# The first projection of a four-layer graph network in three fp32r passes, with the low parts of the weights in another order

## The edit

The first projection's input and weights get high and low parts, and `project_0` is three passes of fp32r. The layer-1 low parts move from VectorE to GpSimd, after the last quarter of the new low part. The score vectors multiply the columns of a block's own two heads alone (the others hold zeros); their first matmul starts the bank. The mixing loop goes block by block, the row of reciprocal degrees is made before the score vectors, the small tiles of `src_lo` are spread on ScalarE, `cnt_mean` and one part of `wr_low` change places on VectorE, GpSimd makes three of the four parts of `wr_low` instead of two, the first half of attention's output comes one head later, and the high part of the last weights comes before the last tiles of `src_lo`.

```diff
 # GpSimd
+            pool.wait_ge(S["w0_hi"], KT)
+            nc.gpsimd.tensor_tensor(w0_low[:, 3], w0_s[:, 3], w0_high[:, 3].bitcast(F32), ALU.subtract).then_inc(S["w0_last"], 1)
+            pool.wait_ge(S["w0_last"], 1)
+            low_weights(ws_s, w_part, "ws_hi", "ws_lo", KT)
             pool.wait_ge(S["prod2_pe"], 1)
...
-            pool.wait_ge(S["wr_lo"], 2)
-            low_weights(wr_s, wr_part, "wr_hi", "wr_lo", KT, first=2)
+            pool.wait_ge(S["wr_lo"], 1)
+            low_weights(wr_s, wr_part, "wr_hi", "wr_lo", KT, first=1)
 # ScalarE
-                nc.scalar.copy(h0T[:, 2 * j:2 * j + 2, :], halves(4 + j)).then_inc(S["h0T_ok"], 1)
+                nc.scalar.copy(h0T_high[:, 2 * j:2 * j + 2, :], halves(4 + j)).then_inc(S["h0T_ok"], 1)
+            act.wait_ge(S["ld_w0"], 16)
+            for k in range(KT):
+                nc.scalar.copy(w0_high[:, k], w0_s[:, k]).then_inc(S["w0_hi"], 1)
...
-            low_tiles(0, 2)
+            low_tiles(0, 1)
...
+            low_tiles(1, 2)
             act.wait_ge(S["sym_ok"], NT)
...
+            low_tiles(2, 3)
...
-            low_tiles(2, 4)
+            low_tiles(3, 4)
...
-            act.wait_ge(S["srclo_ok"], 4)
-            low_tiles(13, PAIRS)
             act.wait_ge(S["ld_w3"], 16)
             act.wait_ge(S["wx_pe"], NT)
             nc.scalar.copy(w_part[0][:], w3_s[:]).then_inc(S["w3_hi"], 1)
+            act.wait_ge(S["srclo_ok"], 4)
+            low_tiles(13, PAIRS)
 # VectorE
-            low_scores(0, 3)
+            for j in range(2):
+                dve.wait_ge(S["h0T_ok"], j + 1)
+                nc.vector.tensor_tensor(h0T_low[:, 2 * j:2 * j + 2, :], halves(4 + j), h0T_high[:, 2 * j:2 * j + 2, :].bitcast(F32),
+                                        ALU.subtract).then_inc(S["h0T_lo"], 1)
+            def low_first(a, b):
+                for k in range(a, b):
+                    dve.wait_ge(S["w0_hi"], k + 1)
+                    nc.vector.tensor_tensor(w0_low[:, k], w0_s[:, k], w0_high[:, k].bitcast(F32), ALU.subtract).then_inc(S["w0_lo"], 1)
+            low_first(0, 2)
...
-            low_scores(3, KT)
+            low_first(2, 3)
...
-            low_self(0, 1)
+            dve.wait_ge(S["rdegb_pe"], 1)
+            dve.wait_ge(S["cnt_act"], NT)
+            nc.vector.tensor_tensor(cnt_mean[:], cnt[:], bank[1][:, 0:N].unsqueeze(1).broadcast_to([P, NT, N]), ALU.mult
+                                    ).then_inc(S["cntmean_ok"], 1)
...
-            low_self(1, 2)
-            dve.wait_ge(S["rdegb_pe"], 1)
-            dve.wait_ge(S["cnt_act"], NT)
-            nc.vector.tensor_tensor(cnt_mean[:], cnt[:], bank[1][:, 0:N].unsqueeze(1).broadcast_to([P, NT, N]), ALU.mult
-                                    ).then_inc(S["cntmean_ok"], 1)
+            low_self(0, 1)
             dve.wait_ge(S["tuT_ok"], 1)
...
-                if h in (5, 6):
-                    attention_out(0, h - 5)
+                if h > 5:
+                    attention_out(0, h - 6)
 # TensorE
+                for k in range(KT):
+                    last = nc.tensor.matmul(bank[6 + t][:], h0T_part[x_part][:, k, t * P:(t + 1) * P], w0_part[part][:, k, :],
+                                            start=(k + i == 0), stop=(k == KT - 1 and i == 2))
...
-                        last = nc.tensor.matmul(bank[3][:, k * SW:(k + 1) * SW], wsT_s[:, n, k * P:(k + 1) * P], a_s[:, n, :],
-                                                start=(k + n == 0), stop=(n == KT - 1), skip_group_check=True)
+                        last = nc.tensor.matmul(own_heads(bank[3][:, k * SW:(k + 1) * SW], n), wsT_s[:, n, k * P:(k + 1) * P],
+                                                own_heads(a_s[:, n, :], n), start=(k + n == 0), stop=True, skip_group_check=True)
...
-            for t in range(NT):
-                for k in range(NT):
-                    if t == 0:
-                        pe.wait_ge(S["hwb_ok"], k + 1)
+            for k in range(NT):
+                pe.wait_ge(S["hwb_ok"], k + 1)
+                for t in range(NT):
                     last = nc.tensor.matmul(bank[MIX + t][:], poly2[:, k, t * P:(t + 1) * P], hwb[:, k, :], start=(k == 0), stop=(k == NT - 1))
```

More of the change, by code:

```diff
@@ L85, in gnn_program @@
         with ExitStack() as head:
-            sb("under_w_l0", [P, 6, D], stack=head)
+            sb("under_w_l0", [P, 4, D], stack=head)
+            h0T_high = sb("h0T_high", [P, KT, N], F32R, stack=head)
             cube_part = [sb(f"cube_{part}", [P, NT, N], F32R, stack=head) for part in ("high", "low")]
@@ L113, in gnn_program @@
         dst_hot = sb("dst_hot", [P, PAIRS, N, 2], BF16)
+        with ExitStack() as front:
+            sb("under_src_lo", [P, 4, N, 2], FP16, stack=front)
+            h0T_low = sb("h0T_low", [P, KT, N], F32R, stack=front)
+            w0_low = sb("w0_low", [P, KT, D], F32R, stack=front)
         src_lo = sb("src_lo", [P, PAIRS, N, 2], FP16)
@@ L131, in gnn_program @@
         w_part = [sb(f"w_{part}", [P, KT, D], F32R) for part in ("high", "low")]
+        with ExitStack() as front:
+            w0_high = sb("w0_high", [P, KT, D], F32R, stack=front)
         xT_part = [sb(f"xT_{part}", [P, KT, N], F32R) for part in ("high", "low")]
         THREE = ((0, 0), (0, 1), (1, 0))
+        THREE_LATE = ((0, 0), (1, 0), (0, 1))
         rows_s = sb("rows_s", [P, rows.shape[1]])
@@ L150, in gnn_program @@
         warm = sb("warm", [P, 1])
-        h0T = prod_s[:, 0:2, :].rearrange("p a (b n) -> p (a b) n", b=2)
+        h0T_part, w0_part = (h0T_high, h0T_low), (w0_high, w0_low)
         wsT_s = probs[:, 4:8].rearrange("p h t n -> p h (t n)")
@@ L226, in gnn_program @@
                      "h0T_pe", "hw_pe", "hwb_ok", "mix_pe", "mixrelu_ok", "sum0_ok", "nmean0_ok",
-                     "sq0_ok", "v_pe", "vb_pe", "vb_ok", "h0T_ok", "h1T_pe", "h1T_hi", "h1T_lo", "ws_hi", "ws_lo", "wr_hi", "wr_lo",
+                     "sq0_ok", "v_pe", "vb_ok", "h0T_ok", "h0T_lo", "w0_hi", "w0_lo", "w0_last", "h1T_pe", "h1T_hi", "h1T_lo", "ws_hi", "ws_lo", "wr_hi", "wr_lo",
                      "w3_hi", "w3_lo", "v_hi", "v_lo", "tu_pe", "tu_ok", "tuT_pe", "tuT_ok", "tuT_lo",
@@ L291, in _, with low_weights @@
             pool.wait_ge(S["ones_ok"], 1)
+            def low_weights(raw, part, high_ok, low_ok, steps=1, first=0):
+                for k in range(first, KT):
+                    pool.wait_ge(S[high_ok], min(k + 1, steps))
+                    nc.gpsimd.tensor_tensor(part[1][:, k], raw[:, k], part[0][:, k].bitcast(F32), ALU.subtract).then_inc(S[low_ok], 1)
+                    pool.wait_ge(S[low_ok], k + 1)
+            pool.wait_ge(S["w0_hi"], KT)
+            nc.gpsimd.tensor_tensor(w0_low[:, 3], w0_s[:, 3], w0_high[:, 3].bitcast(F32), ALU.subtract).then_inc(S["w0_last"], 1)
+            pool.wait_ge(S["w0_last"], 1)
+            low_weights(ws_s, w_part, "ws_hi", "ws_lo", KT)
             pool.wait_ge(S["prod2_pe"], 1)
@@ L298, in _ @@
             pool.wait_ge(S["mask_ok"], 1)
[L300 to L304, removed]
             def scaled_part(out, hot, factor, name, c):
@@ L597, in _ @@
                     nc.vector.tensor_scalar(ew_exp[:].bitcast(I32), ew[:].bitcast(I32), EXPONENT, None, ALU.bitwise_and).then_inc(S["bits_ok"], 1)
-            def low_scores(a, b):
+            for j in range(2):
[3 more added lines that the diff above has]
+            def low_first(a, b):
                 for k in range(a, b):
-                    dve.wait_ge(S["ws_hi"], k + 1)
-                    nc.vector.tensor_tensor(w_part[1][:, k], ws_s[:, k], w_part[0][:, k].bitcast(F32), ALU.subtract).then_inc(S["ws_lo"], 1)
-            low_scores(0, 3)
+                    dve.wait_ge(S["w0_hi"], k + 1)
+                    nc.vector.tensor_tensor(w0_low[:, k], w0_s[:, k], w0_high[:, k].bitcast(F32), ALU.subtract).then_inc(S["w0_lo"], 1)
+            low_first(0, 2)
             for t in range(NT):
@@ L894, in transpose_h, with project_0, own_heads @@
                             last.then_inc(S[name], 1)
[L896 to L902, removed]
+            def project_0(t, i):
+                x_part, part = THREE_LATE[i]
+                if part == 0:
+                    pe.wait_ge(S["w0_hi"], KT)
+                else:
+                    pe.wait_ge(S["w0_lo"], KT - 1)
+                    pe.wait_ge(S["w0_last"], 1)
+                pe.wait_ge(S[("h0T_ok", "h0T_lo")[x_part]], 2)
+                for k in range(KT):
+                    last = nc.tensor.matmul(bank[6 + t][:], h0T_part[x_part][:, k, t * P:(t + 1) * P], w0_part[part][:, k, :],
+                                            start=(k + i == 0), stop=(k == KT - 1 and i == 2))
+                if i == 2:
                     last.then_inc(S["hw_pe"], 1)
+            def own_heads(row, n):
+                return row.rearrange("p (c h) -> p c h", h=H)[:, :, 2 * n:2 * n + 2]
             def score_vectors(a, b):
@@ L911, in score_vectors @@
                     for n in range(KT):
```

(40 more changed lines are left out.)

## What the kernel has to compute

```python
h = relu(layernorm(x))
x = x + relu(out0)          # layer 0: out0 = sum_i dw[i] * adj^i @ (h @ W0 + b0), adj from the edge list
h = relu(layernorm(x))
x = x + gat(h)              # layer 1, 8 heads of 64: Wx = h @ Ws[h] + Wb[h]; scores Wx[dst].a1 + Wx[src].a2 + ab,
                            #   leaky relu, softmax over the edges of a target, weighted sum of Wx[src]
h = relu(layernorm(x))
x = x + sage(h)             # layer 2: mean of neighbours @ Wl.T + bl + h @ Wr.T, relu, normalised over the nodes
h = relu(layernorm(x))
x = x + (weighted_adj @ h) @ W3.T   # layer 3, one weight per edge
```

## The kernel as it stood

| what | value |
|---|---|
| time, median of 3 runs | 107.66 us (107.61 to 107.72) |
| the profiled execution | 107.74 us, its span 106.0 us |
| PE busy | 95.8 us (90%) |
| DVE busy | 81.9 us (77%) |
| ACT busy | 60.8 us (57%) |
| POOL busy | 46.5 us (44%) |
| granted TensorE clock, mean | 0.984 of full |
| chain that ended last | PE 40%, DVE 34%, ACT 10%, POOL 7%, issue 4% |

### Profiler output for the unedited kernel

The page is one execution under the profiler, slowest core; times in us unless marked ns, Lnnn a source line. Parts: engine busy times, 40 slices in busy tenths (PEclk is TensorE's granted clock), DMA queues, the critical chain, the costliest instruction groups (busy, mean ns, idle before and its releaser), DMA issues.

```text
span 106.0 us, 1858 instructions
## 1 busy us (share of the span) xinstructions
PE 95.8 (90%) x662; PEld 76.3 (72%) x663; DVE 81.9 (77%) x202; ACT 60.8 (57%) x135; POOL 46.5 (44%) x47
## 2 busy tenths in 40 slices
PE   5999999899999989896999899999999738979990
PEld 2378673652499957685999789999999416769890
DVE  3799988999765988999989699579758988942241
ACT  3858907678279635999993069835973114723100
POOL 6008995007005999999998000891049500000000
PEclk9999999999999999999999999999999996799999
DMA  2999999950000000000000000000000000000013
GB/s 64 306 343 414 357 388 385 382 206 6 3 0 0 0 6 0 0 0 0 0 0 6 0 0 0 0 6 0 3 3 0 0 0 6 0 0 0 0 66 132
DMA packets 5001, 8.17 MB, mean 77 GB/s; under 512 B 1152, under 2 KB 1408, under 8 KB 4992
## 3 DMA queue, kind: packets, MB, share of 16 engines
q1 hardware_dynamic: 4704, 7.53, 20.0%
q10 hardware_dynamic: 288, 0.52, 1.4%
HBM read 7.53 MB, written 0.52 MB: 76 GB/s over the span
## 4 chain that ended last, share of the span: by engine, by line
PE 40%; DVE 34%; ACT 10%; POOL 7%; issue 4%; DMA 2%; DVEq 0%; ACTq 0%; POOLq 0%
PE bank L880 13%; POOL ew_hi L275 7%; PE bank L956 6%; PE bank L1128 5%; ACT src_lo L376 4%; DVE prod L709 4%; PE bank L1064 4%; PE bank L912 3%; PE bank L991 3%; DVE l_normed L808 3%; DVE dst_hot L559 2%; DMA edges_i<-in_edges 2%; DVE src_hot L559 2%; DVE top L716 2%; DVE bn_sh L806 2%
## 5 line engine op out<-in xcount | busy, mean ns | idle before, releaser
L880 PE MATMUL bank<-src_hot,dst_hot 128*128 128x256 f16 x68 | 17.5, 292 | 0.0
L880 PE MATMUL bank<-src_lo,dst_hot 128*128 128x256 f16 x68 | 17.4, 291 | 0.0
L376 ACT ACTIVATE src_lo<-src_hot,ew_lo 128x256 f16<-128x256 f16 x16 | 7.3, 566 | 5.8 <-POOL ew_scale L281 3.2
L309 POOL TENSOR_TENSOR dst_hot<-dst_hot,ew_scale 128x512 bf16<-128x512 bf16 x6 | 6.6, 1104 | 7.4 <-DVE h L539 7.0
L275 POOL CAST ew_hi<-ew_man 128x34 f16<-128x34 f32 x1 | 7.2, 7153 | 5.9 <-DVE ew_exp L597 5.9
L303 POOL TENSOR_TENSOR wl_low<-w_l2l,wl_high 128x512 fp32r<-128x512 f32 x4 | 5.2, 1296 | 8.8 <-DVE h_low L553 8.6
L863 PE MATMUL bank<-dst_hot,src_hot 128*128 128x256 bf16 x68 | 9.0, 283 | 0.0
L863 PEld LDWEIGHTS bank<-dst_hot,src_hot 128*128 128x128 f16 x68 | 6.7, 99 | 2.9 <-issue 0.9
L1064 PE MATMUL bank<-wx,probs 128*128 128x65 f32 x64 | 8.0, 271 | 0.5 <-DVE probs L725 0.5
L880 PEld LDWEIGHTS bank<-src_hot,dst_hot 128*128 128x128 bf16 x68 | 7.4, 109 | 1.4
L457 ACT ACTIVATE w_l<-prod,tu 128x256 f32<-128x256 f32 x16 | 7.1, 498 | 2.1 <-DVE zmax L709 1.9
(11 more groups left out here) (208 smaller groups left out, 265.9 us busy)
## 6 DMA issues: line engine op xcount, KB each, us to landing
w_l<-in_w SPq DMA_DIRECT2D x1, 1024.0 KB, 6.4
w_l<-in_ws SPq DMA_DIRECT2D x1, 1024.0 KB, 8.6
probs<-in_ws_T SPq DMA_DIRECT2D x1, 1024.0 KB, 10.7
w_l2l<-in_wl_T SPq DMA_DIRECT2D x1, 1024.0 KB, 12.1
w_l<-in_w_T SPq DMA_DIRECT2D x1, 1024.0 KB, 14.9
w_l<-in_wr_T SPq DMA_DIRECT2D x1, 1024.0 KB, 7.0
rows_s<-in_rows SPq DMA_DIRECT2D x1, 538.0 KB, 9.6
x<-in_x ACTq DMA_DIRECT2D x2, 256.0 KB, 2.9
```

Of the source, the lines that this page charges most:

```text
L309: last = nc.gpsimd.tensor_tensor(out[:, g], hot[:, g], factor[:, 2 * g:2 * g + 2].unsqueeze(1).broadcast_to([P, N, 2]), ALU.mult)
L376: last = nc.scalar.activation(src_lo[:, g, :, i], src_hot[:, g, :, i], ACT.Copy, scale=ew_lo32[:, 2 * g + i:2 * g + i + 1])
L880: last = nc.tensor.matmul(halves(2)[:, half, :], dst_hot[:, e // 2, half * P:(half + 1) * P, e % 2], part[:, e // 2, :, e % 2], start=(e + ...
```

## A guess before measuring

Before the mixing matmuls, TensorE was taken to wait for VectorE and ScalarE. Front 1.0 us lost, less 0.4, 0.6 and 2.1 us gained later, made -2.1 us: 105.6 us, range 103.9 to 107.6, faster 0.76.

## On the chip

Run time went up by 3.4%.

The changed kernel takes 111.09 us, the kernel before 107.69 us in the same measurement: a ratio of 1.0338, 95% interval 1.0261 to 1.0416. The profiled execution took 111.35 us.

The account below looks back on a forecast made before the run.

Parts of the forecast that it names:

- The front: Stages ahead of the layer-1 transposes: 1.0 us lost, after about 0.9 us gained in the mixing loop.
- GpSimd's subtractions hold up VectorE: Front: four layer-1 low-part operations of 1.29 us on GpSimd stretch VectorE's small operations up to the polynomial; 2 us lost.
- The way to the other side: Front: GpSimd's five operations block VectorE fully, late wr load holds mixing output; 4 us lost, 108.6 us; slower overall 0.18.
- The late wr load: Ahead of the mixing output: load starts about 24 us instead of 17.6, expected by 29 us, mostly hidden in TensorE's work.
- The mixing loop by blocks: Front's mixing products: two of four left after the last wait instead of three, saving about 0.9 of 2.84 us.
- The score rows: After the front: one wr_low of 1.11 us no longer delays them that long; 0.4 us gained.
- the later attention output: Attention: the last head's probs start sooner, since no output block stands before them; 0.6 us gained.
- The early cast of the last weights: Layer 2: the 1.74 us w_high cast leaves the chain, most of bn_sh's stretch goes, some returns on VectorE's weighing; 2.1 us gained.
- The named part: First projection and score matmuls: buys little, as saved TensorE cycles fall into slack and score matmuls look weight-load bound.

## Looking back

### Why the prediction was wrong

The prediction was 105.6 us, faster; the kernel is slower, 111.09 us against 107.69.

The main cause is the move of the four layer-1 subtractions from VectorE to GpSimd, into the stretch where VectorE makes the symmetric matrix into the first polynomial by short, dependent operations between SBUF buffers. With that move alone, the kernel before went from 107.58 to 111.75 us, and its `cube_high` operations (the first factor of that polynomial) ended 3.16 us later. With those subtractions left out of the changed kernel, the layer-1 transposes began at 34.55 us instead of 38.70, and the median time was 107.76 us, that of the kernel before to within the noise.

**The front, all ahead of the layer-1 transposes, was to lose 1.0 us; it lost 4.30 us.** The mechanism was the one named: GpSimd's subtractions hold up VectorE. Its size was the step that failed: the forecast counted 2 us for it, and the two `cube_high` operations ended 3.87 us later (23.90 against 20.03 us). Two-element operations took 1.11 and 1.10 us instead of 0.23 and 0.16, because each waited for the end of a subtraction of 1.27 us. The single-column operation that stretched from 0.23 to 1.33 us in the profile of before had shown the price of one such meeting, 1.10 us. In the changed kernel the four subtractions, of 1.27 to 1.61 us each, cost VectorE's chain 0.28, 0.88, 0.94 and 1.01 us, 3.11 us in all: three of them cost most of a subtraction, not the 0.5 us each that 2 us for four comes to. The way to the other side that the prediction gave, 4 us lost in the front, named this, together with a late load of `wr` that turned out not to matter. The other 0.76 us of the 3.87 came ahead of the chain: the symmetric matrix began at 18.42 us against 17.66, behind a `w_low` on VectorE that took 1.50 us instead of 0.67 beside the fifth subtraction, that of the first weights.

**A term was missing: TensorE's clock.** While VectorE was held up, TensorE waited 2.75 us for `cube_high`, and then ran at a granted clock of 0.52 for 6 us; four fp32r matmuls of 512 columns of the first projection then took 1.91 us, against 1.09 us at the full clock. With filler matmuls in that wait the clock stayed at 1.00 (that is where the 1.09 us are from) and the layer-1 transposes began 1.78 us earlier, but the median time fell only from 111.09 to 110.68 us. It is a consequence of the held-up VectorE, and by the two profiles the smaller part of the front's loss; how much of the time it is was not settled.

**The late wr load was to be mostly hidden; it was.** It landed at about 30.3 us, against the forecast 29, and after its casts ScalarE still waited 1.59 us for TensorE. With the four subtractions left out and the load held late, the mixing output did have to wait for it, but the layer-1 transposes began at 34.55 us, against 34.40 us in the kernel before.

**The mixing loop by blocks was to save about 0.9 us; it saved 0.85.** From the end of the second `hwb` to that of the mixing products it was 2.05 us, against 2.90 us (`hwb` is the projected input, which the mixing products multiply with the polynomial). That gain lies within the front's loss. No run made this move alone. The three terms, 3.87 us of VectorE, 1.68 us of the clock (the 1.78 us less 0.10, by which VectorE was earlier with the filler matmuls) and 0.85 us gained, come to a loss of 4.70 us; where the other 0.40 us came back was not taken apart.

**The score rows and the later attention output were to save 1.0 us; the stretch from the layer-1 to the layer-2 transposes became 0.86 us shorter.** The sum holds. The stretch took 29.58 us in the changed kernel and also with the filler matmuls, against 30.44 us in the kernel before, and 30.43 and 30.42 us there with the subtractions or the early cast moved alone. How the gain divides between the two terms was not tested. With the four subtractions left out it took 30.63 us, at a granted clock of 0.66 from 34 to 39 us.

**The early cast of the last weights was to save 2.1 us in layer 2; it saved nothing.** The step that failed: the forecast let most of GpSimd's stretching go with the move, and only some return. All of it returned. Alone in the kernel before, the move made the kernel 0.7% slower: GpSimd's four subtractions met VectorE's scalings of the hot tiles, which went from 0.94 to 1.22 us each to 2.05 to 2.31 us each, and `bn_sh`, relieved, from 1.32 to 0.22 us. The last `l_normed` (the end of the layer's norm) came 0.29 us later with the early cast alone. The stretch from the layer-2 transposes to there took 22.88 us in the kernel before, 23.15 with the early cast alone and 23.32 in the changed kernel; the last 0.17 us are not explained. The collision was moved, not removed, and the scalings lie on the same chain as the operations that were relieved.

**The named part, the three passes and the narrow score columns, was to bring little; nothing shows that it brought more.** Eight score matmuls in a row take 0.80 us in the chain with 12 columns and 0.82 us with 48. All of the change but the four subtractions, with the layer-1 low parts left out, took as long as the kernel before (107.76 and 107.58 us). No run had the three passes alone.

### What to carry to other kernels

Work that moves from VectorE to GpSimd is not free because GpSimd was idle: look at what VectorE does in the new place. If that is a chain of short operations between SBUF buffers, count most of a GpSimd operation for each meeting (0.88 to 1.01 us of 1.27 to 1.33 us for three of the four here), and look for a place where VectorE reads PSUM (`sym` took 0.41 us beside a subtraction and 0.42 without) or waits for another engine; no run here tried such a place. When an operation is moved to where it no longer stands on the chain, follow what it releases on other engines, and price where that lands.

### What the runs showed of the hardware

The two engines take turns in some meetings and not in others. In the kernel before with the early cast of the last weights, four VectorE scalings and four GpSimd subtractions went one by one, and both sides paid: the scalings took some 1.1 us more each, the subtractions 8.00 us for four instead of 5.38. But GpSimd's cast of `ew_hi`, 34 elements wide, took 7.15 us in the kernel before, through all of VectorE's back-to-back one-hot operations and three subtractions behind them; with those three moved off VectorE it took 5.35 us and ended 0.08 us after the one-hot operations. Why that cast found no turn between them, the runs don't show. A GpSimd operation that only writes can hold VectorE up too: beside the zeroing of 128x2048 values on GpSimd, VectorE's cast of the edge list (`edges_bf`, 68 elements wide) took 1.29 us instead of 0.20, and ended 0.05 us after it.
